# Latent key and value weights folded into one projection, raw transposes released tile by tile, and values copied before the table load

**Trace summary.** The page is one execution under the profiler, slowest core; times in us unless marked ns, Lnnn a source line. Parts: engine busy times, 40 slices in busy tenths (PEclk is TensorE's granted clock), DMA queues, the critical chain, the costliest instruction groups (busy, mean ns, idle before and its releaser), DMA issues.

```text
span 350.7 us, 7695 instructions; the slowest of 8 cores (345.3 to 350.7 us)
## 1 busy us (share of the span) xinstructions
PE 300.9 (86%) x3096; PEld 199.9 (57%) x3111; DVE 190.0 (54%) x580; ACT 151.4 (43%) x272; POOL 19.7 (6%) x38
## 2 busy tenths in 40 slices
PE   4778977998988988999889788998998899797883
PEld 1346854654646554999556365654446687673462
DVE  2645896436266545112574636646766695955233
ACT  3145452563541454645425382342336673332242
POOL 2001120000000003000000000000021000100300
PEclk9998996999999998999999999999999899999897
DMA  8999997000000000000000000000000000000000
GB/s 201 302 328 348 336 339 258 2 2 0 2 2 0 2 3 1 2 0 2 0 2 2 1 2 0 3 2 0 1 3 2 2 4 0 4 5 2 0 0 17
DMA packets 2307, 19.09 MB, mean 54 GB/s; under 512 B 224, under 2 KB 992, under 8 KB 1376
## 3 DMA queue, kind: packets, MB, share of 16 engines
q1 hardware_dynamic: 2272, 18.60, 16.2%
HBM read 18.46 MB, written 0.13 MB: 53 GB/s over the span
## 4 chain that ended last, share of the span: by engine, by line
PE 65%; DVE 22%; ACT 5%; issue 5%; DMA 1%; POOL 0%; DVEq 0%; ACTq 0%; SPq 0%
PE PS L323 10%; PE PS L1508 5%; PE PS L1529 4%; PE PS L1253 4%; PE PS L1219 3%; PE PS L1263 3%; PE PS L1231 2%; PE PS L1143 2%; PE PS L1874 2%; DVE turned L1367 2%; PE PS L1280 2%; PE PS L906 2%; DVE qk L1371 1%; PE PS L907 1%; PE PS L2296 1%
## 5 line engine op out<-in xcount | busy, mean ns | idle before, releaser
L323 PE MATMUL PS<-masks 128*128 128x512 bf16 x223 | 61.8, 409 | 14.5 <-DMA masks<-in_masks 5.0
L323 PEld LDWEIGHTS PS<-masks 128*128 128x128 bf16 x237 | 21.6, 104 | 46.3 <-issue 8.4
L1353 ACT ACTIVATE big<-PS 128x1536 f32<-128x1536 f32 (+4 forms) x25 | 26.7, 1091 | 33.4 <-PE PS L1253 33.4
L181 ACT ACT_TABLE_LOAD x31 | 39.8, 1283 | 1.4 <-PEq L2584 0.7
L1219 PE MATMUL PS<-masks 128*128 128x256 bf16 (+1 forms) x128 | 24.4, 285 | 3.1 <-DVE qk L1371 1.5
L1367 DVE TENSOR_REDUCE turned<-PS 128x4 f32<-128x512 f32 (+2 forms) x24 | 20.3, 887 | 10.1 <-PE PS L1231 10.1
L1219 PEld LDWEIGHTS PS<-masks 128*128 128x128 bf16 x128 | 11.1, 97 | 13.8 <-DVE qk L1371 5.5
L1563 ACT ACTIVATE big<-PS,w_l_attend 128x256 f32<-128x256 f32 x32 | 13.6, 477 | 10.5 <-PE PS L1529 10.5
L1253 PE MATMUL PS<-qk 32*128 32x128 f32 (+2 forms) x320 | 17.4, 331 | 0.0
L1529 PE MATMUL PS<-UT,w_l_up 128*128 128x256 f32 x64 | 15.4, 384 | 0.4 <-ACT big L1563 0.4
L1508 PEld LDWEIGHTS PS<-w_l_down,big 128*128 128x128 f32 x128 | 15.3, 192 | 0.3
(11 more groups left out here) (373 smaller groups left out, 547.5 us busy)
## 6 DMA issues: line engine op xcount, KB each, us to landing
w_l_up<-in_l_up SPq DMA_DIRECT2D x2, 2048.0 KB, 33.1
w_l_down<-in_l_down SPq DMA_DIRECT2D x2, 2048.0 KB, 38.2
w_l_experts<-in_l_experts SPq DMA_DIRECT2D x1, 3038.0 KB, 14.4
w_l<-in_l SPq DMA_DIRECT2D x1, 2993.5 KB, 53.6
w_l_attend<-in_l_attend SPq DMA_DIRECT2D x1, 1724.0 KB, 21.8
w_l_mixer<-in_l_mixer SPq DMA_DIRECT2D x1, 864.0 KB, 46.1
w_l_mixer<-in_l_mixer SPq DMA_DIRECT2D x1, 593.0 KB, 15.3
w_l_mixer<-in_l_mixer SPq DMA_DIRECT2D x1, 256.0 KB, 4.4
```

Of the source, the lines that this page charges most:

```text
L181: act.preload_act_table(func)
L323: pe.matmul(self.PS[:, bank, :], self.ident_bf[:], self.masks[:, 0:512].bitcast(BF16), start=True, stop=True)
L1353: act.activation(ex[g % 2][:, :, c0:c1], PS[:, base:base + 4, c0:c1], ACT.Exp, scale=scale).then_inc(exp_ready, 1)
```

**Old kernel.**

| what | before |
|---|---|
| median of 3 runs | 353.24 us |
| the profiled execution | 352.56 us, span of its slowest core 350.7 us |
| spans of the eight cores | 345.3 to 350.7 us, granted clock 0.966 to 0.991 |
| busy | PE 300.9 us (86%), DVE 190.0 (54%), ACT 151.4 (43%), POOL 19.7 (6%) |
| chain that ended last | PE 65%, DVE 22%, ACT 5%, issue 5%, DMA 1% |
| table loads | 31, 39.8 us |
| granted clock, 56.0 to 59.9 us | 0.50 |
| granted clock, 59.9 to 63.2 us | 0.92 |

**Reference program.**

```python
x = x + global_latent_attn(rmsnorm(x, norm1_w), ...)
x = x + local_gqa_attn(rmsnorm(x, norm2_w), ...)
# global_latent_attn, 16 query heads of 8, 4 key and value heads:
q = split_heads(x @ wq, H)
latent = x @ w_kv_down          # [256, 128] @ [128, 32]
k = split_heads(latent @ w_k_up, KVH)
v = split_heads(latent @ w_v_up, KVH)
q, k = rope(q), rope(k); q, k = qk_norm(q), qk_norm(k)
merge_heads(sdpa(q, k, v, causal)) @ wo
```

**Modification.** The rows of `g_down` are sent turned (`g_downT`), and the query weights come in the layout of the other attentions, `g_wqkv` of 352 columns, with zeros in the places of keys and values (the queries of `g_wq` were 256 columns). On the chip down and up weights are multiplied, `g_downT` by `g_up` of 96 columns, and copied into those places; then the scaled centring matrix is multiplied by all of `g_wqkv`, behind the first expert's up matmuls, and copied back by ScalarE. The global attention projects by the same lines as the others. Where a raw transpose follows no addition of an earlier norm (the local attention alone), TensorE no longer waits for the stage before nor runs three fillers. In all three attentions that share `project_rope` ScalarE copies the values ahead of the root and the load of Exp.

```diff
--- before.py
+++ after.py
@@ -48,7 +48,7 @@
     "first": ("ident", "L0a_alog", "L0a_inw", "L0a_cout", "L0a_dskip", "L0a_ffw"),
     "l0_mixer": ("L0a_fc", "L0a_proj"),
     "l0_experts": ("iota8", "zeros", "L0f_gate", "L0f_gb", "L0f_b1", "L0f_b3", "L0f_w1", "L0f_w3", "L0f_w2", "L0f_b2"),
-    "l1_mixer": ("centre", "L1a_n1", "L1a_n2", "cosG", "sinG", "cosL", "sinL", "g_wq", "g_down", "g_up", "g_wo", "l_wqkv", "l_wo"),
+    "l1_mixer": ("centre", "L1a_n1", "L1a_n2", "cosG", "sinG", "cosL", "sinL", "g_wqkv", "g_downT", "g_up", "g_wo", "l_wqkv", "l_wo"),
     "l1_attend": ("L1f_ln1w", "L1f_ln1b", "L1f_ln2w", "L1f_ln2b", "L1f_bqk", "L1f_bv", "L1f_bo", "L1f_gb", "L1f_b1", "L1f_b2",
                   "L1f_wq", "L1f_wk", "L1f_wv", "L1f_wo", "L1f_gw"),
     "l1_up0": ("L1f_w1_0",), "l1_down0": ("L1f_w2_0",),
@@ -504,11 +504,14 @@
             sds = at = 0
             if prepare:
                 act.wait_ge(prepared, 1)
-            for _, matrix, _ in prepare:
-                act.activation(matrix, PS[:, SPARE, at:at + matrix.shape[1]], ACT.Identity).then_inc(taken, 1)
+            copies = 0
+            for _, matrix, _, dsts in prepare:
+                for dst, c in dsts:
+                    act.activation(dst, PS[:, SPARE, at + c:at + c + dst.shape[1]], ACT.Identity).then_inc(taken, 1)
+                    copies += 1
                 at += matrix.shape[1]
             if prepare:
-                net.ends["prepared"] = (taken, len(prepare))
+                net.ends["prepared"] = (taken, copies)
             for s, (src, kind, once, tok, _, _, _, add_to) in enumerate(passes):
                 act.wait_ge(var_ready, s + 1)
                 if once is not None:
@@ -537,7 +540,7 @@
             def _(pe):
                 net.after(pe, "pe")
                 at = 0
-                for by, matrix, ready in prepare:
+                for by, matrix, ready, _ in prepare:
                     for sem, count in ready:
                         pe.wait_ge(sem, count)
                     ins = pe.matmul(PS[:, SPARE, at:at + matrix.shape[1]], by, matrix, start=True, stop=True, skip_group_check=True)
@@ -609,8 +612,9 @@
 
         @block.tensor
         def _(pe):
-            net.after(pe, "pe")
-            net.keep_warm(pe, WARM_STATS)
+            if steps:
+                net.after(pe, "pe")
+                net.keep_warm(pe, WARM_STATS)
             for s in range(len(steps)):
                 pe.wait_ge(var_ready, s + 1)
                 net.keep_warm(pe, WARM_VAR)
@@ -867,16 +871,17 @@
 
     w, PS, big = net.w, net.PS, net.big
     norm(net, net.X, "ln", T=net.UT, before=before, need=("l0_experts",), table=ACT.Exp,
-         prepare=[(net.scaled_centre[:], w[name][:], [net.scaled_centre_ready]) for name in ("g_wq", "g_down")])
+         prepare=[(w["g_downT"], w["g_up"], [(net.landed["l1_mixer"], 16)],
+                   [(w["g_wqkv"][:, P:P + VW], 0), (w["g_wqkv"][:, 2 * P + VW:2 * P + 3 * VW], VW)])])
     n = E + 1
     h1 = [big[:, i, 0:TOK] for i in range(2)]
     prod = [[big[:, 2 + half, j * TOK:(j + 1) * TOK] for j in range(2)] for half in range(2)]
     gated, sig = ([big[:, i, j * TOK:(j + 1) * TOK] for j in range(2)] for i in (4, 5))
     act_out = [big[:, 6 + i, 0:TOK] for i in range(2)]
     with net.stage("l0exp", "up h1_ready prod_ready gate_ready sig_ready lin_ready a_ready y_ready acc_ready bias_ready "
-                   "logits_ready centred exp_ready weights_ready turned cwT_ready opened dve_chain") as (
+                   "logits_ready centred exp_ready weights_ready turned cwT_ready opened dve_chain centred_w taken_w") as (
             block, up, h1_ready, prod_ready, gate_ready, sig_ready, lin_ready, a_ready, y_ready, acc_ready, bias_ready,
-            logits_ready, centred, exp_ready, weights_ready, turned, cwT_ready, opened, dve_chain):
+            logits_ready, centred, exp_ready, weights_ready, turned, cwT_ready, opened, dve_chain, centred_w, taken_w):
         @block.tensor
         def _(pe):
             net.after(pe, "pe")
@@ -905,14 +910,19 @@
                         pe.wait_ge(prod_ready, u - 2)
                     pe.matmul(PS[:, b, 0:TOK], w["L0f_w1"][:, e, half, :], net.UT[:], start=True, stop=True)
                     pe.matmul(PS[:, b + 1, 0:TOK], w["L0f_w3"][:, e, half, :], net.UT[:], start=True, stop=True).then_inc(up, 1)
+                if e == 0:
+                    pe.wait_ge(*net.scaled_centre_ready)
+                    pe.matmul(PS[:, 6, 0:w["g_wqkv"].shape[1]], net.scaled_centre[:], w["g_wqkv"], start=True, stop=True).then_inc(centred_w, 1)
                 if e == 1:
                     pe.wait_ge(weights_ready, 1)
                     turn_routing(net, pe, 7, n, turned)
+                    pe.wait_ge(taken_w, 1)
                 if e >= 2:
                     down(e - 2)
             down(n - 2)
             down(n - 1)
             net.ends["pe"] = (y_ready, n)
+            net.ends["prepared"] = (taken_w, 1)
 
         @block.scalar
         def _(act):
@@ -931,6 +941,8 @@
             load_table(net, act, ACT.Sigmoid)
             for e in range(n):
                 if e == 1:
+                    act.wait_ge(centred_w, 1)
+                    act.activation(w["g_wqkv"], PS[:, 6, 0:w["g_wqkv"].shape[1]], ACT.Identity).then_inc(taken_w, 1)
                     act.wait_ge(turned, 1)
                     act.activation(net.cwT[:], PS[0:n, 7, 0:TOK], ACT.Identity).then_inc(cwT_ready, 1)
                 if e + 1 < n:
@@ -1018,35 +1030,20 @@
 
     w, PS, big = net.w, net.PS, net.big
     nh, qk_cols = HEADS + HG, P + HG * HD
-    latent = wqkv is None
     scaled, rotated, swapped = (big[:, i, 0:NT * nh * HD].rearrange("p (t h d) -> p t h d", t=NT, h=nh) for i in (0, 2, 3))
     squares = big[:, 1, 0:NT * nh * (HD + 1)].rearrange("p (t h d) -> p t h d", t=NT, h=nh)
     T_ready, rs_ready = net.T_ready, net.rs_ready
     rms = net.ss[:, :, 0:nh]
     k_bank, q_bank = 4, [5, 6, 7, 4]
-    with net.stage("proj", "lat_ready latT_ready proj_ready squared rot_read summed sd_ready padded turned taken_dve taken_act dve_chain") as (
-            block, lat_ready, latT_ready, proj_ready, squared, rot_read, summed, sd_ready, padded, turned, taken_dve, taken_act, dve_chain):
+    with net.stage("proj", "proj_ready squared rot_read summed sd_ready padded turned taken_dve taken_act dve_chain") as (
+            block, proj_ready, squared, rot_read, summed, sd_ready, padded, turned, taken_dve, taken_act, dve_chain):
         @block.tensor
         def _(pe):
-            if latent:
-                for t in range(NT):
-                    pe.wait_ge(*T_ready[t])
-                    if t == 1:
-                        pe.matmul(PS[0:32, 4, 0:TOK], w["g_down"][:], net.UT[:], start=True, stop=True).then_inc(lat_ready, 1)
-                    u = net.UT[:, t * P:(t + 1) * P]
-                    pe.matmul(PS[:, t, 0:P], u, w["g_wq"][:, 0:P], start=True, stop=True)
-                    pe.matmul(PS[:, 2 + t, 0:P], u, w["g_wq"][:, P:2 * P], start=True, stop=True)
-                pe.wait_ge(latT_ready, 1)
-                for t in range(NT):
-                    u = net.latT[:, t * P:(t + 1) * P]
-                    pe.matmul(PS[:, t, P:qk_cols], u, w["g_up"][:, 0:VW], start=True, stop=True)
-                    ins = pe.matmul(PS[:, 2 + t, P:qk_cols + VW], u, w["g_up"][:, VW:3 * VW], start=True, stop=True)
-            else:
-                for t in range(NT):
-                    pe.wait_ge(*T_ready[t])
-                    u = net.UT[:, t * P:(t + 1) * P]
-                    pe.matmul(PS[:, t, 0:qk_cols], u, wqkv[:, 0:qk_cols], start=True, stop=True)
-                    ins = pe.matmul(PS[:, 2 + t, 0:qk_cols + VW], u, wqkv[:, qk_cols:2 * qk_cols + VW], start=True, stop=True)
+            for t in range(NT):
+                pe.wait_ge(*T_ready[t])
+                u = net.UT[:, t * P:(t + 1) * P]
+                pe.matmul(PS[:, t, 0:qk_cols], u, wqkv[:, 0:qk_cols], start=True, stop=True)
+                ins = pe.matmul(PS[:, 2 + t, 0:qk_cols + VW], u, wqkv[:, qk_cols:2 * qk_cols + VW], start=True, stop=True)
             ins.then_inc(proj_ready, 1)
             net.keep_warm(pe, WARM_PROJECT)
             pe.wait_ge(squared, 1)
@@ -1073,20 +1070,17 @@
         def _(act):
             load_table(net, act, ACT.Sqrt)
             net.after(act, "act")
-            if latent:
-                act.wait_ge(lat_ready, 1)
-                act.activation(net.latT[:], PS[0:32, 4, 0:TOK], ACT.Identity).then_inc(latT_ready, 1)
             act.wait_ge(proj_ready, 1)
             act.activation(squares[:, :, :, 0:HD], PS[:, 0:NT, 0:qk_cols].rearrange("p t (h d) -> p t h d", d=HD), ACT.Square,
                            scale=HD ** -0.5).then_inc(squared, 1)
-            act.wait_ge(summed, 1)
-            act.activation(rms, rms, ACT.Sqrt).then_inc(sd_ready, 1)
-            load_table(net, act, ACT.Exp)
             act.wait_ge(rot_read, 1)
             act.wait_ge(*rs_ready)
```

(11 more changed lines are left out.)

**Predicted.** No engine was taken as full: a chain of short dependent steps across TensorE, ScalarE and VectorE sets the end. Terms -1.5 - 1.2 - 0.4 + 0.2 - 0.1 = -3.0 us take 353.2 to 350.2 us, range 348.0 to 352.2.

**Effect.** The changed kernel took 367.1 us (366.31 to 380.3, 4 runs) against 359.74 us of the kernel before (352.62 to 369.35, 4 runs): ratio 1.04, interval 1.0301 to 1.05, slower by 4%. That median of before includes two executions of 366 and 369 us, which the ratio leaves out, as it does two of the changed kernel's; the two that it keeps, 366.31 and 367.81, have cores at a low clock on both dies alike, so nothing marked them as disturbed. Forecast were 350.2 us.

The account below looks back on a forecast made before the run.

Parts of the forecast that it names:

- The shorter global projection gives 1.5 us: Global attention: latent product, its copy and the second round leave the chain, 1.7 us, of which 1.5 us counted.
- The local attention's transposes, let go without the wait and the three fillers, give 1.2 us: Local attention: projection ends about 1.4 us earlier, but root and reciprocal come close to being last; 1.2 us counted.
- The smaller product in the norm gives back 0.4 us: First expert layer's norm: one product of 96 columns and smaller copies before the first root save 0.4 us.
- The copy of 352 columns costs 0.2 us in the experts: First experts: ScalarE's idle 0.35 us before the routing copy is less than this copy, so 0.2 us is lost.
- Values copied early give 0.1 us: Three attentions: values copied before the root let queries be copied 0.1 us sooner, mostly off the chain; 0.1 us in all.
- the strongest way to lose: TensorE stays at half clock through the global layer, lengthening its matmul chain by some 5 us; kernel about 355 us.

Follow-up runs that it names:

- the folding alone: Changed kernel with the raw transposes' wait and fillers and the old order of the values put back, keeping the folded latent weights: 350.52 us, ratio 0.9867.
- the release alone: Kernel before with only the local attention's raw transposes let go, without the wait for the stage before and three fillers: 352.52 us, ratio 0.9894.

**Why the prediction was wrong.**

The prediction added up what each moved piece of work is worth at the clocks of the trace before, and came to -3.0 us: 350.2 instead of 353.2. Measured were 367.1 us, a ratio of 1.04 (1.0301 to 1.05).

**The main cause of the measured time is the granted clock of TensorE.** Pairs of neighbouring cores were held at 0.81, between the two levels of 1.2 and 2.4 GHz, for some 160 us: core 0 of the profile after from 31.1 to 192.1 us but for two drops to 0.50, cores 6 and 7 from 205.8 us on. A pair held so long is called fallen here, and it is counted by a mean clock under 0.92 on both its cores. Cores at full clock in the same execution took 343.9 to 346.6 us, the fallen ones 358.0 to 363.4. The unchanged stretch from the local attention to layer 2 took 131.3 us on the one kind and 145.1 on the other, and the time is that of the slowest core.

The Trainium skill has this value: TensorE: Matmul & The Clock Gate, section "Seeing it yourself", tells of a limiter of peak current that takes a whole die to 13/16 (0.81) once three cores of it run dense matmuls. The trace agrees in the value, 0.81, but not in the die: on the chip where every execution of the changed kernel had pairs at 0.81, cores 0 and 1 were at 0.81 while cores 2 and 3 of their die had a granted clock of 1.00 from 64 to 188 us, and the measurement decides. In the kernel before, the one execution in the later sets with such a mean clock (367.55 us) had all four cores of a die there, at 0.897 to 0.905.

**Whether it is the change's doing differs from one set of executions to the next.** In the first comparison it can't be told: two of four executions of the kernel before took 366.23 and 369.35 us as well, beside 352.62 and 353.24, and the ratio of 1.04 leaves these two out. On another chip the changed kernel had fallen pairs in 7 of 7 executions (365.65 us) and the kernel before beside it in 0 of 11 (353.5 us): there the change brings the long stretch, and costs 3.4%. On two other chips none of 17 executions of the changed kernel had a fallen pair, and it was faster, 350.83 us at a ratio of 0.9849 (0.9797 to 0.9901) and 350.47 us at 0.9909 (0.9875 to 0.9943). Each chip was used on one occasion only, so the chip and the moment can't be told apart.

The value itself is no work of the change. The kernel before shows it on the chips where nothing counts as fallen: cores 2 and 3 are at 0.81 from 42.5 to about 55 us in one trace, cores 0 and 1 from 46.0 to 49.6 in another, and the changed kernel has the same short stretches on six and on eight cores. What the chip of the 7 executions adds is an earlier start, at 31.5 to 32.6 us, and a length of 160 us. With all fillers doubled, on that chip, 14 of 16 pairs fell instead of 16 of 28. That hints at the load on TensorE, but the kernel before wasn't run with them.

**What of the change brings the long stretch is open.** The suspect is the new product of 352 columns between the first experts' matmuls. On that chip and in the first profile every long stretch at 0.81 that began in the first experts did so 2.9 to 4.1 us after the product's start, and the product keeps TensorE busy without a break for 0.6 us longer. Against it speak two things: cores 6 and 7 of the first profile fell at 205.8 us, in a stretch where only the order of two copies was changed, and the short stretches come at 41 to 48 us, also in the kernel before and in the one with the release of the transposes alone, which don't have the product. A kernel with zeros for this product on four cores had no fallen pair on its chip, and so decided nothing. It wasn't tried on the chip with the 7 executions to leave the product out, or to move it; the folding alone and the release alone ran only where no pair fell.

Step by step, on cores that kept their clock:

- *The shorter global projection gives 1.5 us.* Right: the step from the addition to VectorE's product went from about 5.2 to 3.6 us on most cores, the projection itself from 3.26 to 1.58.
- *The local attention's transposes, let go without the wait and the three fillers, give 1.2 us.* Right in kind, the size was 1.05 us: from 3.75 to 2.70. With this part of the change alone it was the same 2.70 us and 352.5 us for the kernel, ratio 0.9894 (0.9823 to 0.9965).
- *The smaller product in the norm gives back 0.4 us.* It gave 0.54: from 2.24 to 1.70. Of that 0.38 came with the product, as the first copy began so much sooner, and 0.14 with the copies; the 0.47 us before was the time of both copies together.
- *The copy of 352 columns costs 0.2 us in the experts.* It cost 0.28 on the shortest core, from 34.15 to 34.43; the copy of 0.46 us stands right ahead of the routing copy.
- *Values copied early give 0.1 us.* They gave nothing: the attention takes 17.20 us before and 17.26 after, and 17.28 with the folding alone and the values in their old place.

Together that is -1.6 - 1.05 - 0.54 + 0.28 + 0.06 = -2.85 us, against -3.0 in the sum. The kernel as a whole bears it out where no pair falls, by 350.83 against 355.89 us (354.43 in a second set of the kernel before) and 350.47 against 353.41. Single cores say it more evenly: the median span of those with a mean clock above 0.96 went from 348.4 and 348.8 to 346.2 us on the first of these chips, from 348.4 and 348.0 to 345.9 on the other, and from 348.8 to 346.0 on the chip where pairs fell.

**The step that failed** is the one that isn't in the sum: it took the clock of the trace before for that of the kernel after, on all cores and chips. The prediction did name the clock as the strongest way to lose, but as half clock that lasts through the global layer, at 355 us. That didn't happen: the half clock ended at 58 to 61 us on the cores that weren't at 0.81, as before, and at 62.6 and 63.6 on the two that were. What happened was a third value of the clock, which began in the experts at 31 us, where the prediction had only counted TensorE's idle room and called the product free. The sum put the clock's effect at nothing; it measured 16 to 18 us per fallen core. The profile before had no stretch at 0.81 on any of its cores, but one of its three times, 369.35 us beside 353.24 and 352.62, was known and went unused: a time of a second kind in the unchanged kernel was a reason for a wider range and for more than 0.03 on slower. So the sum of the steps was forecast to 0.2 us, with some luck, as the terms were off by 0.1 to 0.2 us each and partly cancelled, and the state of the clock in which the kernel was measured was missed.

**What to carry to other kernels.**

When all eight cores run matmuls at once, look at the span and the clock of every core before any line of the profile: two pairs at 0.81 turned a gain of 3 us into a loss of 14. A mean clock per core hides short stretches, so look at the clock by stretches too before you say that it never fell. Where executions of the unchanged kernel already lie in two groups, forecast both, and give the change a chance to move executions from one to the other. Compare a change of one per cent on more than one chip, and judge its mechanism on cores that kept their clock.

**What the runs showed of the hardware.**

- The granted clock has a value of 0.81 that comes to pairs of neighbouring cores (0-1, 2-3, 4-5, 6-7): both cores of a pair fell within 0.2 us of each other in their own traces, and cores 2 and 3 stayed at 1.00 from 64 to 188 us while 0 and 1 of their die were at 0.81. In the kernel before, the two executions with low means, of 364.58 and 367.55 us, had all four cores 4 to 7 low, so more pairs of a die can be low in one execution.
- It lasts either 3.4 to 14 us at a time, from 41 to 48 us on, in both kernels, or a long time, almost the same wherever both ends were in the trace: 31.1 to 192.1 us, 31.7 to 191.0, and 38.3 to 198.6 in the kernel with twice the fillers, thus 159 to 161 us. The long stretch costs this kernel 16 to 18 us. It isn't the most that can happen: in the execution of 380.3 us cores 4 and 5 had mean clocks of 0.824 and 0.826 and took 376.0 and 378.4 us, of which there is no trace.
- Sets on different chips differ: the same program had fallen pairs in 7 of 7 executions on one and in 0 of 17 on two others. Whether that is the chip or the occasion is open.
- Drops to half clock in the same profiles are another matter: in the kernel before they last some 3 to 7 us and differ from core to core, and its cores ranged from 345.3 us at a mean clock of 0.991 to 350.7 us at 0.966. On a fallen core one lasted longer, from 313.5 to 326.5 us.
